# Local attention's last turns as one straight sequence, with the first MLP group woven in

### Which function is being tuned?

```python
def _layer(x, wqkv, qs, ksc, wo, lg, lb, w1, b1, w2, b2):   # cut
    h = shift_token(x)
    q, k, v = jnp.split(h @ wqkv, 3, axis=-1)               # 8 heads of 64
    q, k = rotary_xpos(l2norm(q) * qs, l2norm(k) * ksc)
    o = local_attention(q, k, v)                            # window 64, causal
    x = x + o @ wo
    h = shift_token(x)
    h = (h - mean(h)) / sqrt(var(h) + 1e-5) * lg + lb
    a, g = jnp.split(h @ w1 + b1, 2, axis=-1)               # 341 hidden units
    return x + (a * gelu(g)) @ w2 + b2
```

### What does the change do?

The loop over turns stops after turn 31, and each engine then runs a list of its own, `drain`, in which the parts of the last pairs stand in a new order. The parts of a turn became functions with the same instructions and waits, apart from the bank of the transposed probabilities, which is now an argument: pairs 30 and 31 take banks 3 and 4. The wait for the residual before the transposes left the part itself and stands in `drain` for pairs 28 and 29 alone; `out_product` got a wait for the residual before it, and `values_mixed` one for the copy of the mix before. The MLP's up-products take banks 5, 3, 2 and 6, 4, 7, and the first third of its first group stands before the last pair's product with `Wo`. The copies of W1 move from the last turns to turns 5 (ACT) and 6 (POOL).

```diff
-def att_loop(eng, tile, base, n, lead_in):
+def att_loop(eng, tile, base, n, lead_in, drain):
...
     for t in range(-1, 8):
-        lead_in(need, t - n)
+        lead_in(need, t)
         tile(need, t, t % 4)
     with eng.Fori(2, n // 4 - 1) as k:
         for dt in range(4):
             tile(need, k * 4 + dt, dt)
-    for t in range(n - 4, n + 5):
-        lead_in(need, t - n)
+    for t in range(n - 4, n):
         tile(need, t, t % 4)
+    drain(need)
...
+        A_BANK, G_BANK = (5, 3, 2), (6, 4, 7)
...
+            def mlp_up(need, g, k):
+                h0, hw = HB[k]
+                need(M["nl"], g + 1)
+                need(M["u"], 3 * g + k - 2, True)
+                if k == 1:
+                    need(M["res"], g - 1)
+                for o, bk in ((0, A_BANK[k]), (HID, G_BANK[k])):
+                    for m, (l, r) in enumerate(((W1h, nTh), (W1h, nTl), (W1l, nTh))):
+                        last = nc.tensor.matmul(bank[bk][0:hw, :], l[:, o + h0:o + h0 + hw], r[:, :],
+                                                start=(m == 0), stop=(m == 2))
+                last.then_inc(M["a"], 1)
+
             def mlp_group(need, g, p):
 
 
                 if valid(g, groups):
-                    need(M["nl"], g + 1)
-                    for k, (h0, hw) in enumerate(HB):
-                        need(M["u"], 3 * g + k - 2, True)
-                        if k == 1:
-                            need(M["res"], g - 1)
-                        for o, bk in ((0, 2 + k), (HID, 5 + k)):
-                            for m, (l, r) in enumerate(((W1h, nTh), (W1h, nTl), (W1l, nTh))):
-                                last = nc.tensor.matmul(bank[bk][0:hw, :], l[:, o + h0:o + h0 + hw], r[:, :],
-                                                        start=(m == 0), stop=(m == 2))
-                        last.then_inc(M["a"], 1)
+                    for k in range(1 if isinstance(g, int) and g == 0 else 0, 3):
+                        mlp_up(need, g, k)
...
# PE
-                def lead_in(att_need, late):
-                    if late == 0:
-                        mlp_shifted(need, 0)
-                    if late == 2:
-                        mlp_transposed(need, 0)
-                        mlp_shifted(need, 1)
-
-                att_loop(pe, att_tile, li, pairs, lead_in)
-                pe.wait_ge(s_mw, lay * (16 * MW) + 16 * MW)
-                pe.wait_ge(s_w1, lay * 2 + 2)
-                pe.wait_ge(s_A, lay * 1 + 2)
+                def lead_in(att_need, t):
+                    pass
+
+                def drain(att_need):
+                    n = pairs
+                    out_product(att_need, n - 5)
+                    value_product(att_need, n - 1, 1)
+                    att_need(A["res"], n - 4)
+                    probs_transposed_f(att_need, n - 4, 0, 7)
+                    mask_product(att_need, n - 2)
+                    score_product(n - 2)
+                    values_mixed(att_need, n - 4, 0)
+                    mlp_shifted(need, 0)
+                    qk_transposed(att_need, n - 1, 1)
+                    out_product(att_need, n - 4)
+                    att_need(A["res"], n - 3)
+                    probs_transposed_f(att_need, n - 3, 1, 7)
+                    mask_product(att_need, n - 1)
+                    score_product(n - 1)
+                    values_mixed(att_need, n - 3, 1)
+                    out_product(att_need, n - 3)
+                    mlp_transposed(need, 0)
+                    probs_transposed_f(att_need, n - 2, 0, 3)
+                    values_mixed(att_need, n - 2, 2)
+                    mlp_shifted(need, 1)
+                    probs_transposed_f(att_need, n - 1, 1, 4)
+                    out_product(att_need, n - 2)
+                    values_mixed(att_need, n - 1, 3)
+                    pe.wait_ge(s_mw, lay * (16 * MW) + 16 * MW)
+                    pe.wait_ge(s_w1, lay * 2 + 2)
+                    att_need(A["e"], n)
+                    mlp_up(need, 0, 0)
+                    out_product(att_need, n - 1)
+                    att_need(A["ote"], n)
+                    att_need(A["res"], n)
+
+                att_loop(pe, att_tile, li, pairs, lead_in, drain)
...
# ACT
 
-                def lead_in(att_need, late):
-                    if late == -1:
+                def lead_in(att_need, t):
+                    if t == 5:
                         mlp_weights_high(lay)
-                    if late == 0:
-                        att_need(A["res"], GROUP)
-                        att_need(A["rot"], pairs)
-                        att_need(A["sqd"], pairs)
-                        mlp_unshifted(need, 0)
-                    if late == 2:
-                        act.wait_ge(s_rt, lay * 2 + 2)
-                        mlp_transposed_out(need, 0)
-                        mlp_unshifted(need, 1)
+
+                def drain(att_need):
+                    n = pairs
+                    qkT_out(att_need, n - 2)
+                    norms_inverse(att_need, n - 1, 1)
+                    values_out(att_need, n - 1, 3)
+                    probsT_out_f(att_need, n - 4, 7)
+                    att_need(A["res"], GROUP)
+                    att_need(A["rot"], n)
+                    att_need(A["sqd"], n)
+                    mlp_unshifted(need, 0)
+                    outT_out(att_need, n - 4)
+                    exps_f(att_need, n - 2, 0)
+                    qkT_out(att_need, n - 1)
+                    probsT_out_f(att_need, n - 3, 7)
+                    outT_out(att_need, n - 3)
+                    exps_f(att_need, n - 1, 1)
+                    probsT_out_f(att_need, n - 2, 3)
+                    mlp_unshifted(need, 1)
+                    act.wait_ge(s_rt, lay * 2 + 2)
+                    mlp_transposed_out(need, 0)
+                    outT_out(att_need, n - 2)
+                    probsT_out_f(att_need, n - 1, 4)
+                    outT_out(att_need, n - 1)
 
                 act.preload_act_table_set("natural_log_exp_and_others")
-                att_loop(act, att_tile, lay * pairs, pairs, lead_in)
+                att_loop(act, att_tile, lay * pairs, pairs, lead_in, drain)
...
# DVE
-                    if late == 0:
-                        mlp_stats(need, 0)
-                    if late == 1:
-                        mlp_normed(need, 0)
-                    if late == 3:
-                        mlp_split(need, 0)
-                        mlp_stats(need, 1)
-
-                att_loop(dve, att_tile, li, pairs, lead_in)
+
+                def drain(att_need):
+                    n = pairs
+                    squares_summed(att_need, n - 1, 1)
+                    norms_clipped(att_need, n - 1, 1)
+                    sums_inverse(att_need, n - 4, 0)
+                    residual(att_need, n - 5)
+                    maxima(att_need, n - 2, 0)
+                    exps_summed(att_need, n - 3, 1)
+                    sums_inverse(att_need, n - 3, 1)
+                    mlp_stats(need, 0)
+                    residual(att_need, n - 4)
+                    exps_summed(att_need, n - 2, 0)
+                    sums_inverse(att_need, n - 2, 0)
+                    maxima(att_need, n - 1, 1)
+                    mlp_normed(need, 0)
+                    residual(att_need, n - 3)
+                    exps_summed(att_need, n - 1, 1)
+                    sums_inverse(att_need, n - 1, 1)
+                    mlp_split(need, 0)
+                    residual(att_need, n - 2)
+                    mlp_stats(need, 1)
+                    residual(att_need, n - 1)
+
+                att_loop(dve, att_tile, li, pairs, lead_in, drain)
...
# POOL
-                def lead_in(att_need, late):
-                    if late == 0:
+                def lead_in(att_need, t):
+                    if t == 6:
                         mlp_weights_low(lay)
-                    if late == 1:
-                        mlp_rstd(need, 0)
-
-
-                att_loop(pool, att_tile, lay * pairs, pairs, lead_in)
-                mlp_rstd(need, 1)
+
+                def drain(att_need):
+                    n = pairs
+                    keys_normalised(att_need, n - 1, 1)
+                    probs_normalised(att_need, n - 4, 0)
+                    probs_normalised(att_need, n - 3, 1)
+                    mlp_rstd(need, 0)
+                    probs_normalised(att_need, n - 2, 0)
+                    probs_normalised(att_need, n - 1, 1)
+                    mlp_rstd(need, 1)
+
+                att_loop(pool, att_tile, lay * pairs, pairs, lead_in, drain)
```

More of the change, by code:

```diff
@@ L552, in _, with projection, out_product @@
                 body(s, s % 2)
+            def projection(bk, slot, col, sem):
+                for k, (l, r) in enumerate(((hTh, Wh), (hTh, Wl), (hTl, Wh))):
+                    last = nc.tensor.matmul(bank[bk][:, :], l[:, slot, :], r[:, col:col + 512],
+                                            start=(k == 0), stop=(k == 2))
+                last.then_inc(sem, 1)
```

(176 more changed lines are left out.)

52 lines of the change are left out of this document (5 added, 47 removed).

### Where does the old version spend its time?

The page is one execution under the profiler, slowest core; times in us unless marked ns, Lnnn a source line. Parts: engine busy times, 40 slices in busy tenths (PEclk is TensorE's granted clock), DMA queues, the critical chain, the costliest instruction groups (busy, mean ns, idle before and its releaser), DMA issues.

```text
span 1171.6 us, 32692 instructions
## 1 busy us (share of the span) xinstructions
PE 1076.0 (92%) x10680; PEld 950.6 (81%) x10680; DVE 894.8 (76%) x2180; ACT 885.6 (76%) x2695; POOL 675.4 (58%) x920
## 2 busy tenths in 40 slices
PE   6899999999999999977999999679869999998697
PEld 6899999999999999966888888568658888886586
DVE  4677778877777777677888888539678888886496
ACT  3788888888888888846999999723359999997432
POOL 4655555555555555347777777511268777776134
PEclk9999999999999999998999999969989999999999
DMA  9400000000010000001111111010011111110001
GB/s 205 100 2 1 2 0 0 0 0 0 0 42 0 0 0 1 2 18 36 29 31 30 28 27 27 14 39 5 4 45 35 30 27 27 31 28 16 1 18 55
DMA packets 75057, 28.01 MB, mean 24 GB/s; under 512 B 56883, under 2 KB 72925, under 8 KB 74846
## 3 DMA queue, kind: packets, MB, share of 16 engines
q1 hardware_dynamic: 73244, 26.53, 9.7%
q10 hardware_dynamic: 1730, 0.43, 0.2%
HBM read 12.30 MB, written 2.10 MB: 12 GB/s over the span
## 4 chain that ended last, share of the span: by engine, by line
PE 45%; POOL 19%; ACT 13%; issue 12%; DVE 9%; ACTq 1%; POOLq 1%; DVEq 0%
PE bank L477 7%; PE bank L504 6%; PE bank L459 6%; PE bank L666 6%; PE bank L493 5%; POOL qr L1392 4%; POOL XC L1392 4%; ACT Pr L775 4%; POOL Pf L1369 4%; PE bank L468 3%; ACT Pf L868 3%; PE bank L681 2%; PE bank L560 2%; DVE mx L968 2%; POOL XC L1384 2%
## 5 line engine op out<-in xcount | busy, mean ns | idle before, releaser
L1348 POOL TENSOR_TENSOR Pr<-Pr,rc 128x512 f32<-128x512 f32 x128 | 133.2, 1040 | 147.5 <-DVE rc L972 147.5
L775 ACT ACTIVATE Pr<-bank,mx 128x128 f32<-128x128 f32 x512 | 180.5, 369 | 9.8 <-DVE mx L968 9.6
L868 ACT ACTIVATE Pf<-bank,fb,rn 128x64 f32<-128x64 f32 x512 | 158.0, 419 | 14.7 <-DVE fb L1157 14.7
L560 PE MATMUL bank<-Whl,hTh 128*128 128x512 f32 x384 | 135.4, 435 | 6.6 <-DVE hTl L1147 6.6
L477 PE MATMUL bank<-KT,QP 128*128 128x128 f32 x1024 | 135.1, 275 | 0.4 <-ACT Pr L775 0.4
L477 PEld LDWEIGHTS bank<-KT,QP 128*128 128x128 f32 x1024 | 125.6, 191 | 0.9 <-ACT Pr L775 0.6
L758 ACT ACTIVATE QP<-bank 128x512 f32<-128x512 f32 x128 | 76.6, 599 | 64.8 <-PE bank L459 64.6
L1020 DVE TENSOR_TENSOR PTl<-bank,PTh 128x512 fp32r<-128x512 f32 x128 | 88.5, 691 | 37.9 <-ACT PTh L763 37.5
L775 ACT ACTIVATION_READ_ACCUMULATOR Pr<-bank,mx 128x1 f32 x512 | 106.8, 209 | 0.0
L1392 POOL TENSOR_TENSOR XC<-XC 128x512 f32<-128x512 f32 x64 | 80.8, 1281 | 23.0 <-DVE XC L1116 23.0
L891 ACT ACTIVATE QP<-bank,b1g 128x512 f32<-128x512 f32 (+1 forms) x48 | 33.0, 687 | 79.3 <-PE bank L666 79.3
(11 more groups left out here) (177 smaller groups left out, 3500.0 us busy)
## 6 DMA issues: line engine op xcount, KB each, us to landing
VX<-V SPq DMA_DIRECT2D x128, 64.0 KB, 2.2
yc<-XC SPq DMA_DIRECT2D x64, 32.0 KB
yc<-XC SPq DMA_DIRECT2D x128, 15.8 KB
XC<-in_ctx SPq DMA_DIRECT2D x1, 1664.0 KB, 21.2
XC<-in_x SPq DMA_DIRECT2D x1, 1664.0 KB, 24.4
out<-XC SPq DMA_DIRECT2D x3, 512.0 KB, 3.2
QP<-in_L_xattn_Wkv SPq DMA_DIRECT2D x1, 1024.0 KB, 7.9
XC<-in_L_ffn_wqkv SPq DMA_DIRECT2D x2, 512.0 KB, 3.7
```

What stands on the lines that cost most here:

```text
L560: last = nc.tensor.matmul(bank[bk][:, :], l[:, slot, :], r[:, col:col + 512], start=(k == 0), stop=(k == 2))
L775: last = act.activation(Pr[:, u4, i, :], sv[:, i, :], ACT.Exp, bias=mx[:, u4, i:i + 1], accum_out=sm[:, u4, i:i + 1])
L868: last = act.activation(Pf[:, p, c, e, :], bank[5 + e][:, c * SEQ:(c + 1) * SEQ], ACT.Exp, bias=fb[:, p, c, e:e + 1], scale=rn[:, p, 2 * c ...
L1348: pool.tensor_tensor(Pr[:, b4, :, :], Pr[:, b4, :, :], rc[:, b4, :, None].to_broadcast([P, 4, KEYS]), ALU.mult).then_inc(s_pn, 1)
```

### How long did it take before?

| | us |
|---|---|
| profiled execution, its own time | 1173.45 |
| its span in the trace | 1171.6 |
| PE busy | 1076.0 (92%) |
| DVE busy | 894.8 (76%) |
| ACT busy | 885.6 (76%) |
| POOL busy | 675.4 (58%) |

### Faster or slower?

Run time went down by 1.1%.

| | before | after |
|---|---|---|
| time, median, us | 1170.14 (1165.71 to 1174.91, 6 runs) | 1157.91 (1157.01 to 1160.06, 6 runs) |
| ratio to before | | 0.9893, 95% interval 0.9867 to 0.9920 |
| span of the profiled execution, us | 1171.6 | 1155.8 |
| PE busy, us | 1076.0 | 1067.9 |

The account below looks back on a forecast made before the run. No engine is full in the last turns; a chain of handovers bounds them. Gains of 8 and 11 us in the two layers, less 1 for copying W1, make 18 us, so 1150 us, range 1140 to 1160.

Parts of the forecast that it names:

- First in the list the squares free the rest some 4 us sooner: Last turns: pair 31's squares, summed behind the MLP's statistics though ready earlier, go first and free the rest 4 us sooner.
- The banks bring about 3 us: Last two pairs: transposes with banks of their own no longer make the pairs pass strictly one after another; about 3 us.
- The third of the group brings about 1.5 us: Tail: one third of the first MLP group goes ahead of the last product with Wo; about 1.5 us of 4.46.
- Copying W1 in turns 5 and 6 costs about 0.5 us a layer: Turns 5 and 6, where ACT has little idle time: copying W1 there costs about 0.5 us a layer.
- 8 us less in the second layer, 11 in the first: Last full turn's end to the MLP's second group: 8 us less in the second layer, 8 plus 3 in the first.
- The first layer gains some 3 us of slow clock: First layer's tail: beyond the same 8 us, some 3 of its 6 us of slow clock are gained.

Follow-up runs that it names:

- the last two experiments: Changed kernel with group 1's MLP shift ahead of pair 29's product again: 1167.20 us; with the first group's third behind the last residual: 1160.19 us.

### Why was the prediction right in its sum and wrong in its parts?

The forecast was 1150 us, 18 less than the 1167.89 known then, with a range of 1140 to 1160. The measured median is 1157.91, 7.9 above the forecast; against the median of before beside it, 1170.14, 12.2 us came.

**The main cause of the gain.** In the second layer the time from ACT's copy of pair 31's transposed queries and keys to that of the MLP's second group fell from 25.6 to 17.5 us, by 8.2. Three parts of the change, each undone alone, give 7.4 of it back: 4.66 us with the MLP's shift and its two ACT copies ahead of pair 29's product again (the kernel then took 1167.2 us), 1.81 with all transposed probabilities in bank 7 (1163.2 us), 0.97 with the first third of the MLP's group behind the last residual (1160.2 us). Before the change ACT had copied pair 29's mix out by 1083.24 us, but the product with Wo that needed it started at 1087.62, since the shift stood ahead of it in PE's stream and waited 3.4 us for a copy that ACT reached only after eight exponentials. The timeline of before (start us, us; ACT's copy of the mix, its exponentials and its copy for the MLP, then PE's shift and pair 29's product with Wo):

```profile
1082.64 0.60 ACT L861 ACTIVATE YT<-bank 128x512 f32<-128x512 f32 x1 [1.33 <-PE bank L626]
1083.14 2.46 ACT L868 ACTIVATE Pf<-bank,fb,rn 128x64 f32<-128x64 f32 x8
...
1086.11 0.44 ACT L876 ACTIVATE bank<-XC 128x256 f32<-128x256 f32 x1
1086.60 1.22 PE L644 MATMUL bank<-XC,shift 128*128 128x256 f32 x2 [3.41 <-ACT bank L876]
1087.62 1.92 PE L573 MATMUL bank<-Wo,YT 128*128 128x128 f32 x8
```

The main cause is that this wait left PE's stream: put back alone it cost 9.3 us in the whole kernel. A part of that, before as in the kernel with it put back, is the lower clock granted around the wait (0.66 from 1085 to 1090 us before). "TensorE: Matmul & The Clock Gate" of the Trainium skill, section "Step-by-step: what each phase is for", says that only weight loads are pulled ahead and that "The MATMULs themselves stay in program order"; the trace agrees, with 4.4 us between the ready operand and its product.

**"First in the list the squares free the rest some 4 us sooner": this step failed.** The squares of pair 31 were summed early, and its keys did come sooner: in the second layer POOL began to scale them 2.55 us after the end of the last full turn, where it was 6.43. But the rest didn't follow. The stretch from ACT's copy of pair 30's queries and keys to that of pair 31's got longer, from 9.7 and 10.2 us to 12.0 and 11.7. POOL's new list put the keys of pair 31 ahead of the probabilities of pair 28. The reciprocals for these were ready by 1057.9 us and POOL was free at 1058.3, but it waited for the norms, scaled the keys and took the probabilities at 1062.4; PE waited 4.9 us for them with pair 30's scores behind. The prediction named this wait and priced it at about 1 us. With those two parts swapped PE's wait was 0.9 us, the stretch 7.0 us in both layers, and the kernel took 1147.5 us, less than was forecast. By these 10.5 us it is the costliest miss.

**"The banks bring about 3 us": mis-sized.** Undone alone they cost 1.8 us a layer. What the prediction didn't see is the shift's wait, though the two shifts are PE's largest wait in the tail of before, 5.5 us in all and 3.4 for the second.

**"The third of the group brings about 1.5 us": mis-sized.** It measured 1.0 us a layer. It fills only the 0.9 us in which PE would wait for ACT's copy ahead of the last product with Wo, and delays that product for the rest of its own 1.6 us.

**"Copying W1 in turns 5 and 6 costs about 0.5 us a layer": mis-sized, with POOL's copy left out.** The move lengthened turns 5 and 6 by 2.1 us in the first layer; with the copies back in the tail, the kernel took 1153.6 us, 4.3 less. The reason given was ACT's little idle time, and ACT's copy of 0.82 us did cost only about 0.6. But POOL's copy of 1.62 us stands on the chain of waits of its full turn and cost 1.5, and the prediction had no term for it. In the tail both copies fit in idle time. Against before the move also gave back some 0.7 us a layer, since there ACT copied in turn 31, a full turn too.

**"8 us less in the second layer, 11 in the first": right in sum.** The two tails, from the end of the last full turn to the products of the MLP's second group, fell by 7.0 and 12.6 us in the profiled executions. That the second layer's 8 nearly came is luck: 4.7 us that weren't foreseen stood in for the squares' 4.

**"The first layer gains some 3 us of slow clock": too small in the profiled executions.** From pair 31's copy to the MLP's second group the same instructions took 6.7 us longer in the first layer than in the second before the change (32.3 against 25.6 us) and 0.2 us after it. So the first layer's 11 came in part from a slow stretch of the one execution that has a trace; that execution took 1173.45 us where the median was 1170.14. How often before ran into it in its other executions can't be seen.

### What carries over to other kernels?

Where in-order engines drain a pipeline, look in the view of waits for an instruction that waits long and ask what stands behind it in its stream that is ready: moving two short pieces of the next stage behind ready work was worth more than new buffers (4.7 us against 1.8 in the second layer). Order each engine's list by when the inputs come, not by which path seems the more important: a part whose input is ready goes ahead of one that still waits. Side work such as a weight split belongs where its engine idles; in full turns 2.4 us of it cost 2.1, and in the tail nothing. A whole turn's cost has to be asked of every engine that gets a piece of it, also of the one that is busy only 58% of the span.

### What did the runs show of the hardware?

In these traces the half clock came after stretches in which PE idled, though not after each of them, and a stretch of the tail can fall into it and stay. Windows of the first layer before (us, busy time of PE, PEld, DVE, ACT, POOL with counts, granted clock, DMA share, GB/s):

```profile
750.00:755.00 5.00, 3.37 (x60) 2.92 (x59) 2.01 (x8) 4.29 (x11) 1.75 (x2) 1.00 0.05 12
755.00:760.00 5.00, 1.59 (x37) 1.29 (x34) 1.61 (x4) 3.90 (x11) 1.04 (x1) 0.87 0.00 0
760.00:765.00 5.00, 3.98 (x14) 3.13 (x14) 2.03 (x5) 0.51 (x1) 0.00 (x0) 0.50 0.00 0
...
770.00:775.00 5.00, 3.09 (x37) 2.56 (x37) 0.29 (x1) 1.26 (x3) 0.00 (x0) 0.50 0.01 3
775.00:780.00 5.00, 4.49 (x14) 3.71 (x15) 1.77 (x7) 1.22 (x1) 0.00 (x0) 0.50 0.25 67
```

The changed kernel:

```profile
745.00:750.00 5.00, 2.46 (x41) 2.02 (x42) 0.00 (x0) 0.88 (x2) 2.27 (x3) 0.65 0.11 26
750.00:755.00 5.00, 4.95 (x55) 4.36 (x50) 3.10 (x15) 3.14 (x10) 1.45 (x2) 0.67 0.00 0
755.00:760.00 5.00, 3.98 (x82) 3.54 (x83) 3.41 (x10) 3.38 (x9) 1.67 (x2) 1.00 0.01 3
```

And with POOL's two parts swapped:

```profile
745.00:750.00 5.00, 3.93 (x67) 3.46 (x60) 3.80 (x15) 3.75 (x13) 3.21 (x5) 1.00 0.11 28
750.00:755.00 5.00, 3.78 (x82) 3.20 (x82) 3.17 (x9) 3.44 (x10) 1.38 (x2) 1.00 0.01 3
```

Before, PE was busy 1.59 of 5 us, then the grant was 0.50, that is 1.2 of 2.4 GHz, for some 25 us, though PE was busy 3.1 to 4.5 us of each 5 from 760 to 780 us. After, it was short; with the 4.9 us wait gone, it didn't come at all in this stretch. "TensorE: Matmul & The Clock Gate" of the Trainium skill, section "What's actually happening", tells of a gate that is set by how busy PE has been; the trace agrees in that the half clock comes after a stretch in which PE idled. That alone doesn't foretell it: early in the second layer PE was busy 1.95 of the 5 us from 855 in the changed kernel, and the grant from 860 to 865 us was 0.50; with W1's copies in the tail it was busy 1.89 of the same 5 us, and the grant stayed 1.00. What separates the two isn't shown.

The spread of the times goes with it. The three kernels in which PE is held behind the MLP's shift spread over 9 to 13 us (before, 1164.77 to 1177.48 in the 13 runs beside the last two experiments; its pieces a turn later, 1170.57 to 1181.19; the shift put ahead, 1162.39 to 1171.65), the other five over 2.3 to 4.5 us. These five have 4 to 7 runs each and the three have 10 to 13, which makes the difference look larger than it is. That the half clock makes this spread is an inference: only one execution of each has a trace.
